# Where second-layer outputs are stored from, and how many sets of expert weights are held

## What was changed

SyncE no longer stores second-layer outputs: ScalarE issues these stores, on its own queue, and there are four `y2o` tiles instead of two. Weights get six sets of buffers instead of four. The fifth lies behind the slot stage's work tiles, the sixth on top of them. Five sets are loaded during the slot stage, one transfer behind every second residual read from the seventh on (before: four sets, one transfer behind every third); the sixth set's first half is requested at the start of the expert stage. TensorE's and SyncE's loops over the expert pairs are written out; ScalarE's and VectorE's go by four pairs a turn instead of two. Reads of residual rows for the combine stage wait for the first and second layers of pair 29; their tiles lie in the sixth set.

```diff
--- before.py
+++ after.py
@@ -75,6 +75,9 @@
 
 
 SLOTS_AT = 4
+YRING = 4
+WAHEAD = 5
+WRING = 6
 TABLE_OPS = 5
 EARLY = IMG2 - 3
 ROOTS_AT = 5
@@ -223,14 +226,19 @@
 
         assert p1.at <= work_at
 
+        spare = Layout(arena, p2.at)
         p3 = Layout(arena, work_at)
         hid = [p3.take(128, F) for _ in range(2)]
         hidT = [p3.take(128, FK, 2 * NB) for _ in range(2)]
         yst = [p3.take(128, 2, NB) for _ in range(2)]
         yst_lo = [p3.take(128, 2, NB) for _ in range(2)]
-        y2o = [p3.take(128, D) for _ in range(2)]
+        y2o = [p3.take(128, D) for _ in range(YRING)]
 
         p4 = Layout(arena, p3.at)
+        for extra in (spare, Layout(arena, p3.at)):
+            w1_s.append(extra.take(128, 3, 2, F // 2))
+            w2_s.append(extra.take(128, 2, FK, D))
+        assert extra.at <= p2.at
         dg = [p4.take(TP, 4, TP) for _ in range(RING)]
         rq = [p4.take(TP, 4, D) for _ in range(RING)]
         y2s = [p4.take(128, D) for _ in range(RING)]
@@ -281,13 +289,13 @@
              "mx_ready", "zm_ready", "ez_ready", "sm_ready", "rc_ready", "en_ready", "pt_ready",
              "rzt_ready", "d_done", "dr_ready", "e_done", "comb_ready", "y_done", "ys_ready",
              "yT_done", "yT_ready"))
-        w1_in = [sem(f"w1_in{u}") for u in range(RING)]
-        w2_in = [sem(f"w2_in{u}") for u in range(RING)]
+        w1_in = [sem(f"w1_in{u}") for u in range(WRING)]
+        w2_in = [sem(f"w2_in{u}") for u in range(WRING)]
         y2_biased = sem("y2_biased")
         (yst_ready, fc1_done, hid_ready, hidT_done, hidB_ready, hidT_ready, fc2_done, y2_ready) = (
             sem(n) for n in ("yst_ready", "fc1_done", "hid_ready", "hidT_done", "hidB_ready", "hidT_ready",
                              "fc2_done", "y2_ready"))
-        y2_out = [sem("y2_out0"), sem("y2_out1")]
+        y2_out = [sem(f"y2_out{u}") for u in range(YRING)]
         y2_in = [sem(f"y2_in{u}") for u in range(RING)]
         (cst_ready, cm_done, st4_ready, mv4_ready, sd4_ready, rs4_ready, nm4_ready, ob_ready) = (
             sem(n) for n in ("cst_ready", "cm_done", "st4_ready", "mv4_ready", "sd4_ready",
@@ -359,24 +367,17 @@
                 sp.dma_start(rin[p.ring].rearrange("p n d -> p (n d)"),
                              r_dram[bass.ds(p.n, 1)].rearrange("a p n -> (a p) n")).then_inc(r_in[p.ring], 16)
 
-            def load_w1(j):
-
-                if later(j, RING):
-                    sp.wait_ge(fc1_done, j.n - RING + 1)
-                sp.dma_start(w1_s[j.ring].rearrange("p g h f -> p (g h f)"),
-                             w1[bass.ds(j.n, 1)].rearrange("a p w -> (a p) w")).then_inc(w1_in[j.ring], 16)
-
-            def load_w2(j):
-
-                if later(j, RING):
-                    sp.wait_ge(fc2_done, j.n - RING + 1)
-                sp.dma_start(w2_s[j.ring].rearrange("p s k d -> p (s k d)"),
-                             w2[bass.ds(j.n, 1)].rearrange("a p w -> (a p) w")).then_inc(w2_in[j.ring], 16)
-
-            def store_y2(j):
-                sp.wait_ge(y2_ready, j.n + 1)
-                sp.dma_start(y2_dram[bass.ds(j.n, 1)].rearrange("a s b d -> (a s b) d"), y2o[j.par]
-                             ).then_inc(y2_out[j.par], 16)
+            def load_w1(n):
+
+                if n >= WRING:
+                    sp.wait_ge(fc1_done, n - WRING + 1)
+                sp.dma_start(w1_s[n % WRING].rearrange("p g h f -> p (g h f)"), w1[n]).then_inc(w1_in[n % WRING], 16)
+
+            def load_w2(n):
+
+                if n >= WRING:
+                    sp.wait_ge(fc2_done, n - WRING + 1)
+                sp.dma_start(w2_s[n % WRING].rearrange("p s k d -> p (s k d)"), w2[n]).then_inc(w2_in[n % WRING], 16)
 
             def load_rq(i):
                 if later(i, RING):
@@ -393,36 +394,30 @@
                 load_r(ringed(0, n))
                 if n == 6:
                     sp.wait_ge(kept, 2 * IMG2)
-                k = n // 3 - 2
-                if n % 3 == 0 and 0 <= k < 2 * RING:
-                    (load_w1, load_w2)[k % 2](ringed(0, k // 2))
+                k = (n - 6) // 2
+                if n % 2 == 0 and 0 <= k < 2 * WAHEAD:
+                    (load_w1, load_w2)[k % 2](k // 2)
             sp.wait_ge(yT_ready, NPAIR)
             sp.wait_ge(comb_ready, NPAIR)
 
-            def step(j):
-                n = j.n if isinstance(j.n, int) else None
-                if n is None or 2 <= n and n + 2 < NPAIR:
-                    load_w2(moved(j, 2))
-                if n is None or n + 5 < NPAIR:
-                    load_w1(moved(j, 5))
-                if n is None or n >= 2:
-                    store_y2(moved(j, -2))
-
-            load_w1(ringed(0, RING))
-            for u in range(RING):
-                step(ringed(0, u))
-            with sp.Fori(1, NPAIR // RING - 2) as i:
-                for u in range(RING):
-                    step(ringed(i, u))
-            for n in range(NPAIR - 2 * RING, NPAIR):
-                step(ringed(0, n))
+            def step(n):
+                if 2 <= n < NPAIR - WRING + 2:
+                    load_w2(n + WRING - 2)
+                if n < NPAIR - WRING - 1:
+                    load_w1(n + WRING + 1)
+
+            load_w1(WAHEAD)
+            load_w2(WAHEAD)
+            load_w1(WRING)
+            for n in range(NPAIR):
+                step(n)
+            sp.wait_ge(fc1_done, NPAIR - 2)
+            sp.wait_ge(fc2_done, NPAIR - 2)
             for u in range(RING):
                 load_rq(ringed(0, u))
-            store_y2(ringed(0, NPAIR - 2))
-            store_y2(ringed(0, NPAIR - 1))
 
             for s in y2_out:
-                sp.wait_ge(s, 16 * (NPAIR // 2))
+                sp.wait_ge(s, 16 * (NPAIR // YRING))
             def load_y2(i):
                 if later(i, RING):
                     sp.wait_ge(cm_done, i.n - RING + 1)
@@ -751,18 +746,18 @@
                 pe.wait_ge(yst_ready, j.n + 1)
                 if later(j, 2):
                     pe.wait_ge(hid_ready, j.n - 1)
-                pe.wait_ge(w1_in[j.ring], 16 * (j.turn + 1))
+                pe.wait_ge(w1_in[j.n % WRING], 16 * (j.n // WRING + 1))
                 for half in range(2):
                     for s in range(2):
                         mm(bank(2 * j.par + half)[64 * s:64 * s + 64, 0:F // 2], yst[j.par][:, s, :],
-                           w1_s[j.ring][:, s, half, :], start=True, stop=False)
+                           w1_s[j.n % WRING][:, s, half, :], start=True, stop=False)
 
             def fc1_rest(j):
                 for s in range(2):
                     for half in range(2):
                         rows = slice(64 * half, 64 * half + 64)
                         last = mm(bank(2 * j.par + half)[64 * s:64 * s + 64, 0:F // 2], yst_lo[j.par][rows, s, :],
-                                  w1_s[j.ring][rows, 2, s, :], start=False, stop=True)
+                                  w1_s[j.n % WRING][rows, 2, s, :], start=False, stop=True)
                 last.then_inc(fc1_done, 1)
 
             def hidden_transposed(j):
@@ -777,34 +772,28 @@
                 pe.wait_ge(hidT_ready, j.n + 1)
                 if later(j, 1):
                     pe.wait_ge(y2_ready, j.n)
-                pe.wait_ge(w2_in[j.ring], 16 * (j.turn + 1))
+                pe.wait_ge(w2_in[j.n % WRING], 16 * (j.n // WRING + 1))
                 for k in range(FK):
                     for s in range(2):
                         last = mm(bank(6)[64 * s:64 * s + 64, 0:D], hidT[j.par][:, k, 64 * s:64 * s + 64],
-                                  w2_s[j.ring][:, s, k, :], start=k == 0, stop=k == FK - 1)
+                                  w2_s[j.n % WRING][:, s, k, :], start=k == 0, stop=k == FK - 1)
                 last.then_inc(fc2_done, 1)
 
-            def expert(j):
-                ahead = moved(j, 1)
-                if not isinstance(j.n, int) or ahead.n < NPAIR:
-                    fc1_main(ahead)
-                if later(j, 2):
-                    fc2(moved(j, -2))
-                if not isinstance(j.n, int) or ahead.n < NPAIR:
-                    fc1_rest(ahead)
-                hidden_transposed(j)
-
-            fc1_main(ringed(0, 0))
-            fc1_rest(ringed(0, 0))
-            for u in range(RING):
-                expert(ringed(0, u))
-            with pe.Fori(1, NPAIR // RING - 1) as i:
-                for u in range(RING):
-                    expert(ringed(i, u))
-            for n in range(NPAIR - RING, NPAIR):
-                expert(ringed(0, n))
-            fc2(ringed(0, NPAIR - 2))
-            fc2(ringed(0, NPAIR - 1))
+            def expert(n):
+                if n < NPAIR - 1:
+                    fc1_main(at(n + 1))
+                if n >= 2:
+                    fc2(at(n - 2))
+                if n < NPAIR - 1:
+                    fc1_rest(at(n + 1))
+                hidden_transposed(at(n))
+
+            fc1_main(at(0))
+            fc1_rest(at(0))
+            for n in range(NPAIR):
+                expert(n)
```

(60 more changed lines are left out.)

## The program it belongs to

```python
logits = jnp.einsum('sd,btd->bst', sl, tok)
dispatch_w = jax.nn.softmax(logits, axis=-1)
combine_w = jax.nn.softmax(logits, axis=-2)
y = jnp.einsum('btd,bst->bsd', xn, dispatch_w)
y = jnp.einsum('sio,bsi->bso', fc1_weight, y) + fc1_bias     # 64 experts, 192 -> 768
y = jax.nn.gelu(y, approximate=False)
y = jnp.einsum('sio,bsi->bso', fc2_weight, y) + fc2_bias     # 768 -> 192
out = jnp.einsum('bsd,bst->btd', y, combine_w)
```

## Baseline

| | before |
|---|---|
| time, median of 3 runs | 1261.57 us (1244.92 to 1305.94) |
| the profiled execution: time, span | 1245.24 us, 1243.4 us |
| mean granted TensorE clock | 0.985 of full speed |
| TensorE busy | 1183.4 us (95%) |
| ScalarE, VectorE, GpSimd busy | 55%, 39%, 8% |
| DMA moved | 161.56 MB, mean 130 GB/s |

### Its profile

How to read it: one execution, slowest core, us unless ns; L and a number is a source line. 1 busy time by engine, 2 the same in 40 slices (tenths; PEclk the granted TensorE clock), 3 DMA queues, 4 the chain that set the end, 5 groups by cost and what they waited for, 6 DMA issues and landing times.

```text
span 1243.4 us, 32330 instructions
## 1 busy us (share of the span) xinstructions
PE 1183.4 (95%) x12430; PEld 804.3 (65%) x12430; DVE 487.7 (39%) x1685; ACT 687.5 (55%) x1232; POOL 97.1 (8%) x236
## 2 busy tenths in 40 slices
PE   7899999999999999999999999998999998989996
PEld 4576667666766676667666766675666455556764
DVE  1124322432243224322432243357888122222665
ACT  1455545554555455545554555668999422223576
POOL 1000000000000000000000000000000111110663
PEclk7899999999999999999999999998999999999998
DMA  6112111211121112111211120024451799997696
GB/s 187 39 51 83 63 48 48 83 63 48 48 86 59 48 48 84 61 48 48 87 58 48 48 87 21 11 89 173 155 190 31 277 422 421 422 422 305 209 273 202
DMA packets 50598, 161.56 MB, mean 130 GB/s; under 512 B 6038, under 2 KB 28480, under 8 KB 38400
## 3 DMA queue, kind: packets, MB, share of 16 engines
q1 hardware_dynamic: 37568, 151.41, 33.4%
q10 hardware_dynamic: 12992, 9.64, 2.5%
HBM read 138.61 MB, written 22.41 MB: 130 GB/s over the span
## 4 chain that ended last, share of the span: by engine, by line
PE 73%; ACT 11%; DMA 9%; issue 3%; ACTq 2%; SPq 1%; DVE 1%; POOL 0%; DVEq 0%; POOLq 0%
PE psum L539 13%; PE psum L466 10%; DMA slot_outputs<-arena 8%; PE psum L555 7%; PE psum L483 6%; PE psum L476 5%; ACT arena L1037 4%; PE psum L487 4%; PE psum L520 4%; PE psum L595 3%; PE psum L570 3%; PE psum L783 2%; PE psum L599 2%; PE psum L525 2%; PE psum L757 2%
## 5 line engine op out<-in xcount | busy, mean ns | idle before, releaser
L856 ACT ACTIVATE arena<-psum,arena 98x784 f32<-98x784 f32 x384 | 329.9, 912 | 275.1 <-PE psum L539 275.1
L539 PE MATMUL psum<-arena 32*98 32x196 f32 x3072 | 177.5, 344 | 6.4 <-ACT arena L856 6.4
L1153 DVE TENSOR_TENSOR arena<-psum,arena 98x384 f32<-98x384 f32 x64 | 32.7, 552 | 371.7 <-PE psum L599 371.7
L539 PEld LDWEIGHTS psum<-arena 32*98 32x98 f32 x3072 | 114.8, 159 | 66.4 <-issue 56.7
L466 PE MATMUL psum<-arena 128*128 128x392 f32 x384 | 137.0, 505 | 0.8 <-DVE arena L1137 0.8
L466 PEld LDWEIGHTS psum<-arena 128*128 128x128 f32 x384 | 70.9, 191 | 56.7 <-issue 10.6
L555 PE MATMUL psum<-arena 98*32 98x196 f32 x2048 | 98.4, 331 | 0.0
L1137 DVE TENSOR_SCALAR arena<-psum,arena 64x392 f32<-64x392 f32 x64 | 43.4, 678 | 103.4 <-PE psum L487 102.9
L783 PE MATMUL psum<-arena 128*64 128x192 f32 x768 | 69.4, 328 | 12.5 <-issue 9.6
L483 PE MATMUL psum<-arena 128*128 128x392 f32 x192 | 73.5, 518 | 6.7 <-DVE arena L1129 6.7
L555 PEld LDWEIGHTS psum<-arena 98*32 98x32 f32 x2048 | 60.0, 109 | 30.5 <-issue 16.2
(11 more groups left out here) (126 smaller groups left out, 1803.4 us busy)
## 6 DMA issues: line engine op xcount, KB each, us to landing
arena<-in_w SPq DMA_DIRECT2D x64, 1152.0 KB, 11.5
arena<-in_x SPq DMA_DIRECT2D x31, 1176.0 KB, 5.2
arena<-residual_rows SPq DMA_DIRECT2D x64, 294.0 KB
residual_rows<-arena SPq DMA_DIRECT2D x32, 294.0 KB
out<-arena ACTq DMA_DIRECT2D x32, 294.0 KB
slot_outputs<-arena SPq DMA_DIRECT2D x32, 96.0 KB, 11.1
arena<-slot_outputs SPq DMA_DIRECT2D x64, 48.0 KB, 3.9
arena<-in_x SPq DMA_DIRECT2D x2, 588.0 KB, 4.7
```

The costliest lines, as they stand in the source:

```text
L539: last = mm(ps_sc[0:TP, c, t * NTOK:(t + 1) * NTOK], k_s[rows, cols(i, t)], qm[p.par][g][rows, i * NTOK:(i + 1) * NTOK], start=True, stop= ...
L856: fn(dst.rearrange("p a t n -> p a (t n)"), ps_sc[0:TP, strips, 0:TWO], ACT.Sigmoid, bias=abias, scale=float(D) ** -0.5).then_inc(sig_done, 1)
```

## Timing with the edit

The edit saved 1.2% of the run time.

The changed kernel takes 1232.15 us (median of 22 runs, 1228.84 to 1293.53), the kernel before 1250.82 us (22 runs, 1243.52 to 1306.28): 0.9879 of it, 95% interval 0.985 to 0.9909. In both kernels some runs are about 60 us longer at a lower mean granted clock (0.92 instead of 0.99 of full speed); the two medians include them, the ratio leaves them out. The profiled execution took 1230.05 us with a span of 1228.3 us, where before had 1245.24 and 1243.4.

A forecast was written before the change was run, and what follows sets the result against it. Stores queued behind weights were taken to hold TensorE to the DMA pitch, 5.84 us against 5.02. Freeing it gains 16.5 us, less 2 us: profiled 1245 becomes about 1231, measured 1234 with upward scatter, range 1224 to 1256 us.

The forecast's parts named there:

- the store gate: Expert stage: stores queued behind weights, with two tiles taking turns, hold TensorE to the DMA pitch; VectorE waited 108.0 us.
- the delivery behind it: Expert stage: DMA must still bring 27 sets and some 26 stores, 66.3 MB or 157.5 us, ending near 1126.
- late weights: Expert stage: weights arriving just in time, covered together with unrolled code by 2 us taken off the 16.5 us gain.
- code fetched through full DMA engines: Expert stage: unrolled code fetched while DMA is full, covered together with late weights by the 2 us taken off.
- The combine stage moves forward unchanged: After the expert stage: the combine stage starts earlier and is otherwise unchanged.
- The way to slower: Denser weight loads delay residual rows and unrolled TensorE code starves, 1.5 us a pair, about 1280 us; slower by over 2% 0.05.

## Review

### Why the prediction was right, and where its terms were off

The prediction said 1234 us with a range of 1224 to 1256 us; the changed kernel took 1232.15 us, 0.9879 of before (0.985 to 0.9909).

**The main cause.** In the expert stage TensorE needs 5.02 us for a pair of experts (its pitch), and the DMA engines need 5.8 us to bring a pair's weights and take its outputs away at 421 GB/s. Before, TensorE had to go at the pace of the DMA engines from pair 6 on, because each output's store took 11.1 us to land behind queued weights, and only two tiles were there to hold outputs until then: VectorE waited 108.0 us for stores. The change takes this coupling away and gives TensorE more sets to live on: 5.02 us now hold to pair 24. The stage fell from 177.65 to 164.44 us, 13.2 of the 15.1 us between the two profiled spans.

**Neither half does it alone.** The prediction named both the store gate and the delivery behind it, and this held. With the stores alone moved, the stage took 173.81 us, 3.8 us less: TensorE then ran out of weights at pair 12 and waited 11.5 us for them. With the weights alone changed and the stores left behind them in two tiles, it took 181.00 us, 3.35 us more, part of it a lower clock; the 10 us that the weights' earlier delivery could have given didn't come. With the moved stores and five sets it took 169.80 us, 4.0 us less than with four (these two kernels also differ in TensorE's and SyncE's written-out loops), and with the sixth set 164.44 us, another 5.4 us less, since with it loading starts at the stage's start and not 4.1 us into it. So the sets bring nothing until the stores are out of the way.

**Queue and tiles do much the same.** The change gave the stores both a queue of their own and four tiles. With six sets, four tiles on the shared queue brought the stage from 181.00 (part of it a lower clock) to 167.97 us, and a queue of their own with two tiles to 164.32 us, as short as with both. So with six sets the own queue is what counts; with it, the two extra tiles bring nothing.

**The size of the gain.** The prediction let TensorE keep 5.02 us a pair from pair 6 to pair 28, which gives 16.5 us, and took off 2 us for late weights and for code fetched through full DMA engines. The sum of 14.5 us for the stage stands against 13.2 measured. The term that was too small is late weights: 3.3 us instead of at most 2. With the first-layer weights of the last four pairs left out, the stage took 161.10 us, so TensorE alone would be done 3.3 us sooner, 16.55 us below the 177.65 us of before. The prediction asked only when the last transfer lands, near 1126 us, against the last second layer, near 1129; they came at 1128.1 and 1130.15 us, so that comparison held. But first-layer weights are wanted earlier than the same pair's second layer, 19.1 us for pair 28 (1101.71 and 1120.84) and 10.6 us for pair 31 (1119.52 and 1130.15), and those of pairs 28 to 31 held TensorE up for 0.5 to 1.0 us each, while the second-layer weights behind them were early enough. The time that the written-out code would take was nil in the same experiment: 5.02 us for each pair to the end.

**The combine stage moves forward unchanged.** From the last second layer to the end it was 98.11 us before and 98.15 us after.

**What the sum got by luck.** The changed kernel's profiled execution reached the expert stage 1.9 us earlier than that of before, by a better granted clock in the first 50 us (0.90 instead of 0.64 from 25 to 35 us). The change has no part in this. Without it, by an estimate from these numbers, the profiled execution would have taken 1232.0 us and not 1230.05, where about 1231 was forecast: a stage gain forecast 1.3 us too large was hidden by it. Between the fastest runs of each kernel the difference is 14.7 us (1243.52 and 1228.84), of which the stage shows 13.2; where the other 1.5 us lie was not settled, though a better start of the same kind in those runs would be of that size.

**The way to slower** was residual rows held up behind denser weight loads in the slot stage, and code starving behind full DMA engines. From the slot stage's first transposes to the first expert it took 112.61 us before (855.03 to 967.64) and 112.59 us after (853.12 to 965.71). The second layers kept 5.02 us up to pair 24 with the DMA engines full. Neither happened.

**One queue or two.** The Trainium skill says in "DMA: Bandwidth & Descriptors", section "Queues, rings and completion order", that each DMA engine goes round the queue rows that have work, a packet at a time, and that SyncE and ScalarE each have a row. By that rule a store on its own row needn't wait for the weights already queued, and the traces agree: with two tiles a store took 11.1 us from issue to landing on the shared queue with four sets and 11.2 us with six, with four tiles and six sets up to 21.3 us there (median of those issued from 1070 to 1080 us), and 7.2 us on ScalarE's queue with six sets, whether there were two tiles or four.

### What to carry to other kernels

Where an engine's pitch equals bytes over DMA rate, ask by which wait the DMA engines hold it: a small store that shares a queue with large loads can tie an engine to the DMA's pace long before its own data runs out. Free that wait first and then add buffers, since each alone may bring little: more tiles for the store's data help on the shared queue, but put small, wanted-soon transfers on another queue than deep prefetches. When checking that prefetched data is in time, compare each transfer with its first use, not only the last one with the end.

### What the hardware showed that was not expected

- A store's latency on a shared queue isn't a constant. With two tiles it was 11.1 us with four sets of weights and 11.2 us with six, a little under two pitches of 5.8 us. With four tiles and six sets it grew with time, 13.8, 18.7 and 21.3 us at 1010, 1040 and 1070 us, as TensorE asks for a pair every 5.02 us and the engines bring one in 5.8, and stopped growing once the full tiles held TensorE to the slower pitch too: 21.4 us from 1090 to 1100 us. So the number of tiles set how far it grew, and two more sets of weights did not.
- Loads from DRAM to SBUF with a few stores ran at 420 to 422 GB/s for over 100 us on the single core in use. The Trainium skill's "DMA: Bandwidth & Descriptors", section "Where 436 GB/s comes from", puts the ceiling of the SBUF ports at 435 GB/s and says that for transfers between HBM and SBUF about 358 GB/s bind. The page's section "Measured (HBM→SBUF, 128 partitions, SWDGE, issued from GpSimd)" ties about 358 GB/s to both cores of a pair streaming. Here one core ran, and the measurement decides: it is nearer to 435 GB/s.
- TensorE's clock fell to its lower level, 1.2 GHz, for part of the window from 1130 to 1135 us (0.66 granted) in the kernel with the weights alone changed, after TensorE had stood for 2.08 us before its second layer; that layer took 3.81 us instead of 2.18. In the kernel before, waits of up to 0.7 us a pair left the clock at 1.00 (1050 to 1100 us).
